# Six instead of eight one-hot tables in the first block of a DLRM embedding tower, with earlier picks and a reordered ending

**Profile.** How to read it: one execution, slowest core, us unless ns; L and a number is a source line. 1 busy time by engine, 2 the same in 40 slices (tenths; PEclk the granted TensorE clock), 3 DMA queues, 4 the chain that set the end, 5 groups by cost and what they waited for, 6 DMA issues and landing times.

```text
span 396.5 us, 13967 instructions
## 1 busy us (share of the span) xinstructions
PE 358.0 (90%) x6221; PEld 324.5 (82%) x6221; DVE 226.0 (57%) x323; ACT 182.1 (46%) x507; POOL 267.2 (67%) x290
## 2 busy tenths in 40 slices
PE   0758879996999999999999999999999899998876
PEld 0657869996899999899889989998889778786876
DVE  3899788895856588346634573556445553112040
ACT  3595463445135362355534553555345626435332
POOL 3777777777777777777777777777777777770000
PEclk9999999998999999999999999999999999999699
DMA  7999753434233233333423133233442221110000
GB/s 195 251 249 253 136 124 93 137 86 113 67 91 91 77 94 78 78 87 91 84 81 89 53 90 81 67 86 86 83 88 57 61 57 55 53 56 15 0 3 2
DMA packets 24475, 36.07 MB, mean 91 GB/s; under 512 B 6909, under 2 KB 18173, under 8 KB 24417
## 3 DMA queue, kind: packets, MB, share of 16 engines
q1 hardware_dynamic: 14930, 15.16, 17.9%
q0 software_dynamic: 9024, 18.50, 17.1%
q10 hardware_dynamic: 462, 1.54, 1.4%
HBM read 35.16 MB, written 0.01 MB: 89 GB/s over the span
## 4 chain that ended last, share of the span: by engine, by line
PE 65%; POOL 20%; issue 8%; DMA 3%; ACT 3%; DVE 1%
POOL rows_in L488 20%; PE pick_ps L527 11%; PE pick_ps L529 10%; PE mlp_ps L594 10%; PE gram_ps L546 9%; PE turn_ps L510 7%; PE mlp_ps L610 6%; PE mlp_ps L590 4%; PE mlp_ps L575 3%; DMA rows_in<-tbl,ids_sb 2%; PE mlp_ps L563 2%; DMA ids_sb<-ids 1%; PE mlp_ps L621 1%; ACT pairs_row L694 1%; ACT vecs L865 1%
## 5 line engine op out<-in xcount | busy, mean ns | idle before, releaser
L488 POOL DMA_INDIRECT rows_in<-tbl,ids_sb x282 | 266.4, 945 | 90.0 <-issue 83.5
L731 DVE TENSOR_TENSOR hots<-id_rows,row_of 125x1024 fp32r<-125x1024 int32 (+1 forms) x145 | 167.9, 1178 | 94.4 <-PE pick_ps L529 93.1
L527 PE MATMUL pick_ps<-hots,tab_hi 125*128 125x256 f32 x558 | 160.7, 318 | 17.7 <-DVE hots L731 17.3
L529 PE MATMUL pick_ps<-hots,tab_lo 125*128 125x256 f32 x558 | 142.7, 285 | 0.0
L527 PEld LDWEIGHTS pick_ps<-hots,tab_hi 125*128 125x128 f32 x558 | 107.7, 193 | 21.8 <-issue 18.4
L529 PEld LDWEIGHTS pick_ps<-hots,tab_lo 125*128 125x128 f32 x558 | 108.2, 194 | 0.8
L865 ACT COPY vecs<-turn_ps 128x128 f32<-128x128 f32 (+3 forms) x140 | 61.6, 521 | 53.1 <-PE turn_ps L510 51.8
L510 PE MATMUL turn_ps<-ident,rows_in 128*128 128x128 f32 x298 | 49.5, 286 | 10.4 <-DMA rows_in<-tbl,ids_sb 5.8
L546 PEld LDWEIGHTS gram_ps<-vecs 128*26 128x26 f32 x4096 | 44.0, 103 | 17.1 <-issue 4.4
L546 PE MATMUL gram_ps<-vecs 128*26 128x26 f32 x4096 | 53.4, 191 | 5.0 <-issue 1.8
L594 PE MATMUL mlp_ps<-pairs_col,w_pairs 117*128 117x256 f32 (+1 forms) x192 | 45.2, 372 | 0.0
(11 more groups left out here) (54 smaller groups left out, 179.4 us busy)
## 6 DMA issues: line engine op xcount, KB each, us to landing
id_rows<-id_columns SPq DMA_DIRECT2D x32, 256.0 KB
rows_in<-tbl,ids_sb POOLq DMA_INDIRECT x282
rows_in<-dense SPq DMA_DIRECT2D x16, 64.0 KB
vecs<-tbl SPq DMA_DIRECT2D x2, 448.0 KB
w_pairs<-W_top SPq DMA_DIRECT2D x3, 234.0 KB
w_pairs<-tbl SPq DMA_DIRECT2D x1, 560.0 KB
hidden<-tbl SPq DMA_DIRECT2D x1, 560.0 KB
w_sb<-W_top SPq DMA_DIRECT2D x1, 512.0 KB
```

Source lines behind the costliest of these rows:

```text
L488: nc.gpsimd.indirect_dma_start(rows_in[:, k % E_RING, i, :], None, tables[f], bass.IndirectOffsetOnAxis(ap=ids_sb[:, t * F + f:t * F + f + ...
L527: nc.tensor.matmul(out, tab_hi[0:KR, chunk_at[i] + c, :], hots[0:KR, a % HOT_RING, k, :], start=(c == 0), stop=False)
L529: mm = nc.tensor.matmul(out, tab_lo[0:KR, chunk_at[i] + c, :], hots[0:KR, a % HOT_RING, k, :], start=False, stop=(c == chunks[i] - 1))
L731: nc.vector.tensor_tensor(hots[0:KR, a % HOT_RING, 0:w, :], id_rows[0:KR, u % ID_RING, at:at + WIDE].unsqueeze(1).to_broadcast([KR, w, WIDE]),
```

**Starting point.**

| what | us |
|---|---|
| median of 3 runs | 399.81 (397.44 to 400.64) |
| profiled execution, its own time | 398.28 |
| its span | 396.5 |
| TensorE busy (matmul) | 358.0 (90%) |
| GpSimd busy | 267.2 (67%) |
| VectorE busy | 226.0 (57%) |
| ScalarE busy | 182.1 (46%) |
| GpSimd idle before its 282 gathers | 90.0, of which issue 83.5 and the wait for the ids 4.4 |

**Computes.**

```python
e = jnp.stack([tbl_f[ids[:, f]] for f in range(26)], axis=1)      # (2048, 26, 128)
sd = jnp.einsum('bfd,bd->bf', e, dense)
ss = jnp.einsum('bfd,bgd->bfg', e, e)
z = jnp.concatenate([dense, sd, ss[:, iu, ju]], axis=1)           # upper triangle
h = jnp.concatenate([z, dense], axis=1)
h = jnp.maximum(h @ W_top1 + b_top1, 0.0)
h = jnp.maximum(h @ W_top2 + b_top2, 0.0)
y = h @ W_top3
```

**Modification.** The first block picks six tables by one-hot instead of eight, so that two more tables are gathered in tiles 0 and 1; the split of the three tables left is done between the bursts of tile 0. Table loads are issued in the order of use (table 3 on ScalarE's queue, 4 on SyncE's), and the load of `w1_pairs` moves to tile 1. `RAMP` goes from 20 to 12 bursts: picks reach their full lead after 12 bursts. In `pairs`, each chunk waits for the rows that hold its features, no longer for the last two fills at chunk 0. In the ending, the pairs, layer 1 and layer 2 of the last group but one are spread differently between the turns and bursts.

```diff
@@ -47,10 +47,10 @@
 HOT_WIDE = 4
 ID_RING = 3
 GATHER_GROUP = 4
-ACT_LOADS = [0, 2, 4]
+ACT_LOADS = [0, 2, 3]
 
 HOT = [0, 7, 8, 10, 15, 22, 23, 24, 6]
-HOT_TABLES = [8, 8, 9, 8, 9, 8, 9, 8]
+HOT_TABLES = [6, 8, 9, 8, 9, 8, 9, 8]
 GROUPS = [2, 2, 2, 2, 2, 2, 2, 1, 1]
 KR, KR_A = 125, 112
 
@@ -132,7 +132,7 @@
 
     BURSTS = 4
     PER_BLOCK = BLOCK * BURSTS
-    RAMP, FLAT = 20, TILES * BURSTS - 10
+    RAMP, FLAT = 12, TILES * BURSTS - 10
 
     def steps_after(t, i):
 
@@ -167,8 +167,8 @@
     after = {(t, i): [] for t in range(TILES) for i in range(BURSTS)}
     before = {t: [] for t in range(TILES + 1)}
     late = {part: [] for part in ("layer1", "layer2", "layer3")}
-    for i in range(HOT_TABLES[1], NH):
-        after[0, 1 + 2 * (i - HOT_TABLES[1])] += [("table", i, 0)]
+    for i in range(HOT_TABLES[0], NH):
+        after[0, i - HOT_TABLES[0]] += [("table", i, 0)]
     after[2, 0] += [("w1_add", 0, 0)]
     G = len(GROUPS)
     LAST = TILES - 1
@@ -194,7 +194,7 @@
 
         features = [f for f in range(C) if first_pair[f] < (c + 1) * PC]
         on_dve = sum(f in LAST_ON_DVE for f in features)
-        return on_dve, len(features) - on_dve
+        return on_dve, len(features) - on_dve, features[-1]
 
     def ending():
 
@@ -228,15 +228,14 @@
         out[LAST - 1, 0] = place(LAST, range(UNITS - units_to[BLOCKS - 1])) + l1_b[:1]
         out[LAST - 1, 1] = l1_b[1:2]
         out[LAST - 1, 2] = l1_b[2:3]
-        x = turn(LAST, 0) + l1_b[3:] + rows_c[:1] + l2_b[:1] + rows_c[1:2] + l2_b[1:] + rows_c[2:3] + turn(LAST, 1)
-        x += layer3_of(b) + rows_c[3:] + turn(LAST, 2) + pairs_c + l1_c[:1] + turn(LAST, 3) + l1_c[1:3] + turn(LAST, 4)
+        x = turn(LAST, 0) + l1_b[3:] + rows_c[:1] + l2_b[:1] + rows_c[1:2] + pairs_c[:1] + turn(LAST, 1)
+        x += l2_b[1:] + rows_c[2:3] + pairs_c[1:2] + turn(LAST, 2) + layer3_of(b) + rows_c[3:] + turn(LAST, 3)
+        x += pairs_c[2:] + l1_c[:2] + turn(LAST, 4)
         out[LAST - 1, BURSTS - 1] = x
         g = G - 1
-        for i in range(BURSTS):
-            out[LAST, i] = []
-        out[LAST, 1] = l1_c[3:]
+        out[LAST, 0], out[LAST, 1], out[LAST, 2], out[LAST, 3] = l1_c[2:3], l1_c[3:], l2_c[:1], []
         tail = [("wide1", g, 0), ("last_rows", g, 0), ("last_rows", g, 1), ("last_copy", g, 0), ("last_copy", g, 1)]
-        tail += l2_c[:1] + [("last_pairs", g, 0), ("last_pairs", g, 1), ("wide1", g, 1)] + l2_c[1:]
+        tail += l2_c[1:] + [("last_pairs", g, 0), ("last_pairs", g, 1), ("wide1", g, 1)]
         tail += [("last_pairs", g, 2), ("wide1", g, 2)] + layer3_of(c) + [("wide1", g, 3)]
         return out, tail + layer2_of(g) + layer3_of(g)
 
@@ -255,7 +254,7 @@
 
         out = []
         n = steps_after(0, -1)
-        table_after = {chunk_at[i] - 3 * HOT_WIDE: i for i in range(2, HOT_TABLES[1])}
+        table_after = {chunk_at[i] - 3 * HOT_WIDE: i for i in range(2, HOT_TABLES[0])}
         assert max(table_after) < n
         for s in range(n):
             out.append(("pick", 0, s))
@@ -427,7 +426,7 @@
             load_table(sp, 1)
             load_dense(0)
             load_ids(1)
-            load_table(sp, 3)
+            load_table(sp, 4)
             load_ids(2)
             load_table(sp, 5)
             load_table(sp, 6)
@@ -448,15 +447,15 @@
                          allow_slow_non_contiguous=True).then_inc(weights_landed, 16)
             sp.wait_ge(table_lo, lows_to[last_in["w2"] + 1])
             sp.dma_start(w2_sb[:, :, :], w2.rearrange("(k p) n -> p k n", p=P)).then_inc(weights_landed, 16)
-            sp.wait_ge(table_lo, lows_to[last_in["w1_pairs"] + 1])
-            for c in range(CH):
-                sp.dma_start(w1_pairs[0:PC, c, :], w1[D + c * PC:D + (c + 1) * PC, :]).then_inc(weights_landed, 16)
             u = 5
             for t in range(TILES):
                 while u < units_shown(t):
                     load_ids(u)
                     u += 1
                 if t == 1:
+                    sp.wait_ge(table_lo, lows_to[last_in["w1_pairs"] + 1])
+                    for c in range(CH):
+                        sp.dma_start(w1_pairs[0:PC, c, :], w1[D + c * PC:D + (c + 1) * PC, :]).then_inc(weights_landed, 16)
                     sp.wait_ge(table_lo, lows_to[last_in["hidden"] + 1])
                     sp.dma_start(w1_second, w1[D + PAIRS:2 * D + PAIRS, :]).then_inc(weights_landed, 16)
                 if t + 2 < TILES:
@@ -567,9 +566,9 @@
             def pairs(g, c):
 
                 w = GROUPS[g] * QUAD
-                if c == 0:
-                    wait_taken(pe, use_at["rows", g, FILLS[-1]])
-                    wait_taken(pe, use_at["rows", g, FILLS[-2]])
+                for fill in FILLS:
+                    if c == min(k for k in range(CH) if last_copied(k)[2] >= fill[0]):
+                        wait_taken(pe, use_at["rows", g, fill])
                 b = take_bank(use_at["pairs", g, c])
                 for j in range(J):
                     mm = nc.tensor.transpose(mlp_ps[b][0:PC, j * w:(j + 1) * w],
@@ -654,7 +653,7 @@
 
             def last_pairs(g, c):
 
-                on_dve, on_act = last_copied(c)
+                on_dve, on_act, _ = last_copied(c)
                 pe.wait_ge(last_rows_dve, on_dve)
                 pe.wait_ge(last_rows_act, on_act)
                 for j in range(J):
```

**Estimate beforehand.** The prediction took GpSimd's never-idle gather chain as the bound up to TensorE's last wait at 312 us, and TensorE's own work after it: 399.8 + 5.0 - 2.3 = 402.5 us, range 398.5 to 405.8.

**After the run.** Slower: a run takes 2.0% more time than it did.

| | us | against the kernel before |
|---|---|---|
| before, same chip | 398.95 (397.44 to 400.64) | 1 |
| changed kernel | 406.63 (406.1 to 408.59) | 1.020, 95% interval 1.0142 to 1.0259 |

The change costs 7.7 us. The profiled execution of the changed kernel has a span of 406.2 us (its own time is 408.59 us), 9.7 us over the 396.5 us of the profile before. It is the slowest of its four executions (406.10, 406.24, 407.03 and 408.59 us), so the two profiles lie 2.0 us further apart than the medians.

The account below looks back on a forecast made before the run.

Parts of the forecast that it names:

- the turn at which TensorE last meets this chain: TensorE's last turn that waits for a gather: start moves from 312.14 to about 317.1 us.
- the saving at the start: First block: VectorE relieved and TensorE 18 pick steps fewer, but no time saved, since gathers decide at 312 us.
- the wait at the last meeting: TensorE's wait for a gather at the 312 us turn, 1.38 us before: was to grow, as TensorE comes earlier.
- 5.0 us for the gathers: GpSimd's chain that is never idle: 4 more gathers at 1.249 us each add 5.0 us.
- 2.3 us for the ending: Ending: spread pairs close some TensorE gaps and work shortens if the clock holds, together 2.3 us saved.
- the forecast's strongest slower case: Ending closes no gap and moved layer 2 work delays the last dot products by 1.1 us: 405.9 us.
- whether the clock of TensorE would hold: TensorE at 360 to 380 us, granted clock 0.82 to 0.83: if it holds, work shortens, within the 2.3 us.

**Why the prediction was wrong.**

**The main cause was named, and it is the gathers.** Two one-hot tables fewer in two tiles are 4 gathers more on a chain of GpSimd that is never idle. The forecast put the turn at which TensorE last meets this chain at 317.1 us instead of 312.14; it started at 317.82 us. Three runs show the cause: with eight tables put back and all else of the change kept the kernel took 398.87 us (0.9995 of the kernel before), six tables alone in the kernel before cost 6.4 us, and four gathers whose rows nobody uses, added to the kernel before, cost 7.5 us, as much as the change (7.7 us).

The Trainium skill, "DMA: Bandwidth & Descriptors", section "SWDGE vs HWDGE vs iDMA", says that for DMAs issued from GpSimd software on that engine computes the descriptors. The trace of the changed kernel agrees as far as it can: GpSimd is busy for 0.95 us with each gather and issues the next 0.30 us later, while the DMA engines' mean busy share is only 0.33 from 120 to 200 us. What GpSimd does in the 0.95 us no trace here shows.

**That the saving at the start would not count was right.** VectorE is relieved (5.92 instead of 10.00 us busy from 30 to 40 us), and the time did not fall. TensorE's waits for gathers grew to 19.6 us in 17 waits, from 5.8 us in 4. Not all of this is the gathers' doing: with eight tables put back the waits were still 12.3 us, at no cost. And the wait at the last meeting did not grow, as the forecast had it: it was 1.36 us after 1.38.

**The step that failed: the sum, 5.0 us for the gathers less 2.3 us for the ending.** The forecast priced the gathers by the chain of GpSimd alone, and took 2.3 us off because the new ending was to close gaps of TensorE while its clock held. That made 2.7 us; the kernel became 7.7 us slower, and its 406.63 us lie above even the forecast's strongest slower case, 405.9 us. Both terms were wrong.

- The ending gave back nothing that can be measured. The kernel with the new ending and eight tables took 0.9995 of the time of the kernel before (0.9952 to 1.0039); 2.3 us less would be 0.994. In the changed kernel's profile the gain is there, 1.85 us between the dot products of tiles 14 and 15, but the layers moved into the last tile's bursts take back 1.24 us, close to the 1.1 us that the forecast had only in its slower case.
- The four gathers cost more than their 5.0 us on GpSimd. Four unused ones with nothing else changed cost 7.5 us (6.2 to 8.9 by the interval of the ratio); six tables alone cost 6.4 us (3.7 to 9.6, which leaves room for 5.0). The forecast asked whether the clock of TensorE would hold, and counted a gain if it did and nothing if it fell further. It fell further, in these profiles: to 0.50 for ten microseconds behind a wait for a gather in the kernel with four unused ones, and from 394 us to the end in the changed kernel. There the last work, from the third of the last four groups of layer 1 matmuls to the store, takes 404.37 - 393.68 = 10.69 us; before, at full clock, 394.65 - 388.24 = 6.41 us. That is 4.3 us, more than all that the new order moved.

That the loss behind the last meeting goes with the clock and not with the order can be read from the profiles. From the start of the turn at which TensorE last meets the gathers to the end of the span the kernel before has 84.4 us. The two profiles with the half clock at the end have 88.4 us (the changed kernel) and 88.6 us (the same with its old ending). The four with the full clock there have 84.1 us (eight tables, new ending), 84.8 us (four unused gathers), 85.5 us (one layer 2 half put back) and 85.8 us (six tables alone).

**What the clock is bound to is shown in part.** In the kernel with the four unused gathers the half clock follows a 2.89 us wait of TensorE for a gather and, by this reading, makes it some 2 to 3 us later than the gathers alone would (the turn of 312.14 us starts at 320.04 us; in the kernels with six tables it starts at 316.9 to 317.8 us). With matmuls put into the waits of the ending the clock stays full in the stretches that they fill, and the kernel took 403.69 us without its slowest execution. But the old ending in the changed kernel gave two executions at 404 us and two at 408.5 us, and the same wait of 1.05 us in front of the last matmuls was followed by the half clock in the changed kernel and by the full clock in the one that differs from it only by its eight tables.

The Trainium skill, "TensorE: Matmul & The Clock Gate", Part 1, says that the throttled clock is the default and that activity releases it, and warns that where the change falls differs between runs of one kernel. The kernel with four unused gathers fits the release: its clock is 0.50 from 280 to 290 us, with TensorE busy for 9.70 of the 10 us, and 0.99 in the next ten; that the throttled clock is the default no trace here shows. The four executions of the changed kernel with its old ending, two near 404 and two near 408.5 us, fit the warning, but only one of them was traced.

**What stays open:** why the clock falls in some executions and not in others, and so how the 2.7 us over the 5.0 us of the gathers are shared among the places where it fell. The profile of the changed kernel is of its slowest execution, so its 4.3 us are not the price in the median; and over its four executions the mean clock does not follow the time (0.972, 0.972, 0.969 and 0.963 at 408.59, 407.03, 406.24 and 406.10 us). No run fixed the clock over the whole kernel.

**What to carry to other kernels.**

Look for the engine whose instructions follow each other with nothing but issue between them, whatever its busy share (67% here): work moved onto it was paid in full here (4.5 to 5.5 us at the last gather for four), and work taken from the engines that meet it later brought no time. Before a saving at the start is counted, find the last place where the end still waits for that chain. And where TensorE is made to wait more, leave room in the range for its clock, on the slow side too: here 2.7 us more came on top of the direct 5.0, and the clock is the part of them that the profiles show.

**What the runs showed of the hardware.**

The granted clock of TensorE cost more than expected in a kernel whose mean clock is 0.97. In the changed kernel it fell to 0.50 behind a stretch from 390 to 394 us in which TensorE was busy for 2.96 of 4 us, and stayed there to the end although TensorE was busy for 8.90 of the 10 us that followed; the group of 16 layer 2 matmuls took 3.75 us instead of 2.02. How busy TensorE was in that stretch does not decide it: the kernel with six tables alone was busy for the same 2.96 us from 390 to 394 us, and its clock stayed at 1.00 behind them. The changed kernel with its old ending ran in 403.5 to 404.3 us or in 408.4 to 408.7 us, with mean clocks of 0.983 to 0.987 or 0.966 to 0.969.
